# Sixteen heads of a batch scored in one step on four 32-row strips, biases added by GpSimd, and a new order

## The chip, the cores and the metric

One Trainium2 chip, one of its cores. A core has TensorE (PE, matrix products into the eight banks of PSUM), VectorE (DVE), ScalarE (ACT), GpSimd (POOL), SyncE (SP, which issues the DMAs here) and sixteen DMA engines. The metric is the device time of one execution in microseconds; the median of the runs is quoted.

## What is computed

Six blocks, each `x = layernorm(x + block(x))`, over x of 16 batches x 128 positions x 128 channels, all in float32. Three of the blocks are attentions with 16 heads of 8 channels. Cut to what matters here:

```python
# block 1 (stage L): attention with relative positions
scores = (Q @ K^T + gather(Q @ pos_key^T) + gather(K @ pos_query^T)^T) * scale   # per batch and head, 128 x 128
ctx    = softmax(scores) @ V
x      = layernorm(x + (ctx @ Wo^T + bo))
# block 2 (stage R): decayed linear attention on ctx_1024
# block 3 (stage F): fp4-quantized gated FFN of width 352
# block 4 (stage A): causal attention with 64 heads of one channel
# block 5 (stage X): attention with 16 heads, k and v from ctx_1024, a mask and a window
energy = where(mask + window == 0, -1e20, q @ k^T)
x      = layernorm(x + (softmax(energy / sqrt(128)) @ v @ Wo^T + bo))
# block 6 (stages M and E): attention with 16 heads, then a layernorm and eight experts (2 x 256 wide)
```

## The kernel before

All of x stays in SBUF (`X`, 16 batches). The work is a graph of steps named (engine, stage, kind, index), with stages in the order "LRFAXME". `work()` writes down for each step its planned cost, the steps that it comes after, and the buffers that it takes; `Order` then plays the graph and writes one list of steps for each engine. Among the steps that are ready it takes the one of lowest rank, and the rank is made of the batch pair, of the tables `SKEW`, `HASTE` and `EARLY`, and of the longest way that follows. `build` emits each engine's list in that order. An engine works through its list strictly in order, and steps wait for each other by semaphores; so a step that isn't ready holds all that stands behind it on its engine.

Buffers are rings of slots. `T` is the eight PSUM banks (`ps_T0` to `ps_T7`, 128 x 512 float32), which all products share; `S` is the scores in SBUF (`Sb`, 3 slots of 1024), `KX` the expanded keys (2 slots). `RES` and `RE` are residuals before a layernorm.

The three 16-head attentions (L, X, M) share their code. A batch is scored in two units of eight heads, so i = 2j + u for batch j and half u. For each unit:
- `kx` (DVE, L1447) writes the keys four times, each time with all channels but those of one head cleared (`k_by_head`, 128 x 512), with the mask `kmask`.
- `qk` (PE): in stage L first eight transposes of the position term into PSUM (L966), then two products (L969), each with 64 rows of `qT` against 64 rows of `KX`, each for four heads and into a bank of its own. The two use different 64-row strips of the array.
- `pc` (DVE, L1475 in L, L1470 in X) adds the second position term or the mask while it moves a bank of scores to SBUF; `qk` (DVE, L1485) takes the least value of each row; `ex` (ACT, L1222) is the exponential, one instruction for each head; `tr` (PE, L979) transposes four heads, ACT copies them (L1226), `pv` (PE, L988) multiplies with the values. In stage M there is no `pc`: the scores stay in PSUM until their exponentials are done.

Then for each batch: `oN` and `oT` (transposes L997, L1003, with the division on DVE between them), and `oP` (L1014), the output product. The output bias is added in the same bank by a second product, a matrix of ones against the bias (L1015); DVE adds the old x (L1525) and takes the statistics, POOL finishes the layernorm (L1288, L1289, L1296). Stage A has its own scores: `dots` (L1089, L1096), an exponential by ACT (L1246) and `apv` (L1111), which multiplies on four strips of 32 columns and holds two units of `dots` in two slots of `Sb`. The position terms of stage L are made in two long blocks of products (L951), eight batches each, which ACT and DVE serve (L1212, L1435). Stage E multiplies with the experts (L1144, L1156).

## Time and profile before

| | us |
|---|---|
| median of 3 runs | 959.96 (959.70 to 960.72) |
| the profiled execution | 958.51 |
| its span on the core, first to last instruction | 956.6 |
| TensorE busy in it | 874.9 |
| VectorE busy | 689.0 |
| ScalarE busy | 685.3 |
| GpSimd busy | 251.3 |
| mean granted TensorE clock, share of full | 0.976 |

The rows that follow further down come from the profiled execution. "Busy" of an engine is the time covered by at least one of its instructions; matrix products overlap each other, so a group's busy time over its count is less than the mean duration of one. A float32 product shows as two records, so the 192 products of L969 stand as 384. An idle engine that nobody waits for costs nothing.

### The profile page before, as it was taken

What the parts mean: (1) busy time and instruction counts of PE and PEld (TensorE: products, weight loads), DVE (VectorE), ACT (ScalarE), POOL (GpSimd) and SP (SyncE); (2) the same over time, 40 slices, a digit from 0 to 9 for tenths busy, and PEclk for the clock granted to TensorE, in tenths of its full rate; (3) what the DMA queues carried; (4) which work ended last, traced back from release to release, by engine and by line L of the source; (5) the groups of instructions that cost most, each with busy time, mean ns of one, the idle gap of its engine ahead of it and who ended that gap; (6) DMA issues with size and microseconds to landing.
All of it is one profiled execution on the core that took longest, in us unless ns stands there. A gap on an engine that the chain in (4) does not pass through costs nothing.

```text
span 956.6 us, 22832 instructions
## 1 busy us (share of the span) xinstructions
PE 874.9 (91%) x8693; PEld 618.9 (65%) x8693; DVE 689.0 (72%) x1706; ACT 685.3 (72%) x1949; POOL 251.3 (26%) x481
## 2 busy tenths in 40 slices
PE   6999999999977787899899898999999999989996
PEld 5997678987755544555554575655756556657875
DVE  5867787659898988686967699685754678755452
ACT  4566987659652764777877878888776899887542
POOL 0000103002426250443132123651332103333142
PEclk9999999999988996899999999999999999999998
DMA  3000000001101113110202000031020000000000
GB/s 114 2 1 1 2 1 1 1 1 61 30 12 40 25 35 101 31 24 2 52 2 47 8 1 13 2 69 26 7 53 7 2 2 2 1 8 1 8 6 12
DMA packets 27595, 19.39 MB, mean 20 GB/s; under 512 B 17344, under 2 KB 25664, under 8 KB 27232
## 3 DMA queue, kind: packets, MB, share of 16 engines
q1 hardware_dynamic: 27488, 17.93, 7.9%
q8 instruction: 71, 1.16, 0.5%
q14 instruction: 36, 0.29, 0.1%
HBM read 12.94 MB, written 5.18 MB: 19 GB/s over the span
## 4 chain that ended last, share of the span: by engine, by line
PE 63%; DVE 16%; ACT 15%; issue 3%; DMA 1%; POOL 1%; SPq 1%; POOLq 0%; DVEq 0%; ACTq 0%
PE ps_T L951 12%; ACT scores L1222 10%; PE ps_T L969 7%; PE ps_T L979 6%; PE ps_T L1156 6%; PE ps_T L1111 5%; PE ps_T L1144 5%; PE ps_T L988 4%; PE ps_T L1089 2%; PE ps_T L925 2%; PE ps_T L966 2%; ACT weightsT L1226 2%; PE ps_T L1096 2%; DVE scores L1475 2%; DVE least L1485 2%
## 5 line engine op out<-in xcount | busy, mean ns | idle before, releaser
L1288 POOL TENSOR_TENSOR statistics<-statistics,epsilon 128x1 f32<-128x1 f32 x128 | 29.6, 231 | 640.8 <-DVE statistics L1377 640.7
L1222 ACT ACTIVATE scores<-scores,least 128x128 f32<-128x128 f32 x512 | 157.3, 394 | 29.9 <-DVE least L1485 29.6
L1246 ACT ACTIVATE scores<-ps_T 128x512 f32<-128x512 f32 x256 | 135.3, 603 | 43.8 <-PE ps_T L1096 43.5
L979 PE MATMUL ps_T<-weights,scores 128*128 128x128 f32 x768 | 114.3, 285 | 17.7 <-ACT weightsT L1226 6.2
L1226 ACT COPY weightsT<-ps_T 128x512 f32<-128x512 f32 x192 | 105.6, 600 | 24.5 <-PE ps_T L979 23.6
L979 PEld LDWEIGHTS ps_T<-weights,scores 128*128 128x128 f32 x768 | 86.6, 144 | 48.3 <-issue 18.9
L969 PE MATMUL ps_T<-k_by_head,qT 64*128 64x512 f32 x384 | 106.2, 635 | 2.2 <-ACT scores L1222 1.3
L1212 ACT COPY positions<-ps_T 128x512 f32<-128x512 f32 x128 | 74.9, 585 | 45.6 <-PE ps_T L951 45.6
L1447 DVE TENSOR_TENSOR k_by_head<-kT,weights 128x512 f32<-128x512 f32 x96 | 65.1, 692 | 45.5 <-PE ps_T L969 42.7
L1296 POOL TENSOR_SCALAR x<-residual,statistics 128x128 f32<-128x128 f32 x96 | 82.5, 862 | 6.4
L1485 DVE TENSOR_REDUCE least<-scores 128x4 f32<-128x512 f32 x128 | 80.8, 676 | 0.0
L1289 POOL TENSOR_TENSOR statistics<-statistics,minus_half 128x1 f32<-128x1 f32 x128 | 74.4, 581 | 10.0
L1144 PE MATMUL ps_T<-xT,positions 128*128 128x256 f32 x256 | 73.9, 388 | 1.6 <-ACT positions L1254 0.9
L1222 ACT ACTIVATE scores<-ps_T,least 128x128 f32<-128x128 f32 x256 | 70.2, 403 | 4.5 <-DVE least L1485 4.5
L1111 PE MATMUL ps_T<-scores,queries_by_head 128*32 128x512 f32 x512 | 69.2, 611 | 2.4 <-ACT scores L1246 2.1
L1257 ACT ACTIVATE positions<-ps_T,positions 128x256 f32<-128x256 f32 x128 | 58.2, 485 | 11.6 <-PE ps_T L1148 8.2
L951 PE MATMUL ps_T<-queries_by_head,pos_key 128*128 128x128 f32 x512 | 58.7, 276 | 6.3 <-DVE queries_by_head L1435 3.2
L988 PE MATMUL ps_T<-weightsT,values 128*32 128x128 f32 x1536 | 62.2, 284 | 1.1 <-ACT weightsT L1226 0.9
L1525 DVE TENSOR_TENSOR residual<-ps_T,x 128x128 f32<-128x128 f32 x96 | 27.1, 282 | 49.4 <-PE ps_T L1009 30.6
L951 PEld LDWEIGHTS ps_T<-queries_by_head,pos_key 128*128 128x128 f32 x512 | 57.8, 192 | 7.5 <-issue 5.4
L1089 PEld LDWEIGHTS ps_T<-consts_bf 32*128 32x128 bf16 x1024 | 29.5, 94 | 48.4 <-issue 40.5
L1156 PE MATMUL ps_T<-positions 128*128 128x128 f32 x512 | 59.8, 275 | 0.0
(217 smaller groups left out, 1736.3 us busy)
## 6 DMA issues: line engine op xcount, KB each, us to landing
positions<-k_rows SPq DMA_DIRECT2D x32, 72.0 KB
positions<-q_rows SPq DMA_DIRECT2D x32, 72.0 KB
positions<-in_experts SPq DMA_DIRECT2D x1, 2048.0 KB, 9.5
q_rows<-positions SPq DMA_DIRECT2D x8, 192.0 KB
positions<-in_weights SPq DMA_DIRECT2D x1, 1271.5 KB, 6.6
x<-in_x SPq DMA_DIRECT2D x8, 128.0 KB, 4.7
positions<-in_ctx SPq DMA_DIRECT2D x8, 128.0 KB, 2.2
positions<-in_mask SPq DMA_DIRECT2D x8, 128.0 KB, 2.2
```

What stands on the lines that cost most here:

```text
L951: last = mm(o[n // 4][:, S * (n % 4):S * (n % 4) + S], lhsT=(PQ if m else PK)[:, S - 1 - q:2 * S - 1 - q], rhs=QE[:, c % 2, S * n:S * n + ...
L969: last = mm(o[b][:], lhsT=qT[64 * b:64 * b + 64, slot["QT", (s, p)], j % 2, :], rhs=KX[64 * b:64 * b + 64, slot["KX", (s, i)]].rearrange(" ...
L979: last = pe.transpose(o[:, S * n:S * n + S], Sb[:, slot["S", (s, i)], c:c + S], ident)
L988: last = mm(o[32 * quad:32 * quad + 32, 0:S], lhsT=V[:, slot["V", (s, j)], 32 * h:32 * h + 32], rhs=ET[:, slot["ET", (s, i)], S * n:S * n ...
L1111: last = mm(o[32 * strip:32 * strip + 32, :], lhsT=VZ[:, p % 2, j % 2, RG * strip + c // 4, :], rhs=Sb[:, slot["S", (s, n)], 512 * b:512 * ...
L1144: mm(o[:, 0:2 * S], lhsT=ew1[:, S * f:S * f + S], rhs=pairs(xT[:, slot["XT", (s, p)]]), start=True, stop=False, skip_group_check=True)
L1156: last = mm(o[:, 0:D], lhsT=HID[:, f, S * (i % 2):S * (i % 2) + S], rhs=ew2[:, D * f:D * f + D], start=False, stop=f == NF - 1)
L1222: ins = A(dst[:, S * x:S * x + S], src[:, S * x:S * x + S], ACT.Exp, scale=-1.0, bias=least[:, n, 4 * bank + x:4 * bank + x + 1])
L1226: ins = nc.scalar.copy(ET[:, slot["ET", (s, i[0])], 512 * i[1]:512 * i[1] + 512], o[:])
L1246: ins = A(Sb[:, slot["S", (s, i)], 512 * b:512 * b + 512], o[:], ACT.Exp)
L1296: ins = g.tensor_scalar(res if s == "M" else X[:, i, :], res, st[:, n, 6:7], st[:, n, 9:10], ALU.subtract, ALU.mult)
L1485: v.tensor_reduce(least[:, n, 4 * b:4 * b + 4], scores.rearrange("p (h k) -> p h k", h=4), AX.X, ALU.min) \
```

## The change

- **Scores.** A batch is scored in one `qk` step: one `kx` with a four-column mask (DVE), in stage L sixteen transposes in a row, then four products, each with 32 rows of `qT` against 32 rows of `KX`, into four banks. The step takes four of the eight banks at once. The permutation of the rows of Wo and of the value bias that the halves needed is gone.
- **Scores in SBUF.** `Sb` has eight slots of 512, each taken and given back by itself, in place of three of 1024. Stage A's `dots` take two of them for each unit.
- **Biases.** In stages L and X the product with ones is gone. A setup step makes the bias as a full 128 x 128 tile (in L with the value bias folded in), and a new POOL step `xb` adds it to `X` once that batch's x has been transposed; DVE's addition of x waits for it. Stage M keeps its product with ones.
- **Order.** `SKEW`, `HASTE` and `EARLY` have other numbers. The rule that kept the two halves' `kx` together is gone.
- Small buffers move: residuals of stage E, routing scratch and reciprocals of stage A lie in the `positions` area, and the transposed `wdown` takes the place of setup weights once these are used.

```diff
-SLOTS = {"T": 8, "XT": 4, "QT": 4, "KT": 4, "KX": 2, "V": 2, "S": 3, "ET": 2, "PT": 2,
+SLOTS = {"T": 8, "XT": 4, "QT": 4, "KT": 4, "KX": 2, "V": 2, "S": 8, "ET": 2, "PT": 2,
...
-SKEW = 21.1
-HASTE = [-236.9, -197.8, 9, -25.6, -124.8, -82.2, 291.1]
+SKEW = 30
+HASTE = [-103.3, -120.8, -39.5, -115.1, -788.6, -170.5, 319.2]
...
-                        for n, h in enumerate(local_heads(u)):
-                            mm(o[n // 4][:, S * (n % 4):S * (n % 4) + S], lhsT=posb[:, j % OCT, 0, h, :], rhs=ident, is_transpose=True,
-                               start=n % 4 == 0, stop=False, skip_group_check=True)
-                    for b in range(2):
-                        last = mm(o[b][:], lhsT=qT[64 * b:64 * b + 64, slot["QT", (s, p)], j % 2, :],
-                                  rhs=KX[64 * b:64 * b + 64, slot["KX", (s, i)]].rearrange("p h k -> p (h k)"),
-                                  start=s != "L", stop=True, skip_group_check=True)
-                        last.then_inc(T.full_of(uses[b]), 1)
+                        for h in range(H):
+                            mm(o[h // 4][:, S * (h % 4):S * (h % 4) + S], lhsT=posb[:, j % OCT, 0, h, :], rhs=ident, is_transpose=True,
+                               start=h % 4 == 0, stop=False, skip_group_check=True)
+                    for r in range(4):
+                        mm(o[r][:], lhsT=qT[32 * r:32 * r + 32, slot["QT", (s, p)], j % 2, :],
+                           rhs=KX[32 * r:32 * r + 32, slot["KX", (s, j)]].rearrange("p h k -> p (h k)"),
+                           start=s != "L", stop=True, skip_group_check=True).then_inc(T.full_of(uses[r]), 1)
...
-                        mm(o[:, 0:D], lhsT=x, rhs=w(wnames[s][3]), start=True, stop=False)
-                        last = mm(o[:, 0:D], lhsT=w("ones"), rhs=w(wnames[s][4]), start=False, stop=True)
+                        last = mm(o[:, 0:D], lhsT=x, rhs=w(wnames[s][3]), start=True, stop=s != "M")
+                        if s == "M":
+                            for due in T.taken(pe, ("setup", "bo", 0)):
                                 pe.wait_ge(*due)
+                            last = mm(o[:, 0:D], lhsT=w("ones"), rhs=w("M_bo"), start=False, stop=True)
...
+                elif k == "xb":
+
+                    if s == "L":
+                        pool.wait_ge(x_loaded[i // 2], 16)
+                    for due in T.filled(pool, (s, "xT", i)):
+                        pool.wait_ge(*due)
+                    for due in T.taken(pool, ("setup", "bo", 1 if s == "L" else 2)):
+                        pool.wait_ge(*due)
+                    nc.gpsimd.tensor_tensor(X[:, i, :], X[:, i, :], w(wnames[s][4]), ALU.add).then_inc(sigs["biased"].next(step), 1)
...
-                    v.tensor_tensor(KX[:, slot["KX", (s, i)]], kT[:, slot["KT", (s, p)], j % 2, :].unsqueeze(1).to_broadcast([128, 4, S]),
-                                    w("kmask")[:, 4 * u:4 * u + 4].unsqueeze(2).to_broadcast([128, 4, S]), ALU.mult) \
+                    v.tensor_tensor(KX[:, slot["KX", (s, i)]], kT[:, slot["KT", (s, i // 2)], i % 2, :].unsqueeze(1).to_broadcast([128, 4, S]),
+                                    w("kmask").unsqueeze(2).to_broadcast([128, 4, S]), ALU.mult) \
```

Three places show how instructions moved. First, TensorE behind the first block of position products, where the first batches of stage L are scored. L966 (now L968) are the transposes of the position term, L969 (now L971) the products, L979 the transposes of the exponentials, L911 and L936 (now L912 and L937) transposes of x and the value products. Before:

```order
L966 MATMUL ps_T<-weights,positions 128x128 x8
L969 MATMUL ps_T<-k_by_head,qT 128x512 x2
L979 MATMUL ps_T<-weights,scores 128x128 x4
L936 MATMUL ps_T<-weights,xT 128x128 x2
L911 MATMUL ps_T<-weights,x 128x128 x2
L925 MATMUL ps_T<-xT,weights 128x256
L979 MATMUL ps_T<-weights,scores 128x128 x4
```

After:

```order
L968 MATMUL ps_T<-weights,positions 128x128 x16
L971 MATMUL ps_T<-k_by_head,qT 128x512 x4
L937 MATMUL ps_T<-weights,xT 128x128 x2
L912 MATMUL ps_T<-weights,x 128x128 x2
L979 MATMUL ps_T<-weights,scores 128x128 x4
L926 MATMUL ps_T<-xT,weights 128x256 x2
L979 MATMUL ps_T<-weights,scores 128x128 x12
```

Where halves were scored (8 transposes and 2 products), whole batches are (16 and 4), and the first exponentials are transposed after two whole batches in place of three halves.

Second, TensorE in stage X at batches 2 and 3, with the numbers of the banks. L1111 is `apv` of stage A, L1046 the FFN. Before, from the first half of batch 2 on to the first half of batch 3:

```order
L969 MATMUL ps_T6<-k_by_head,qT 128x512
L969 MATMUL ps_T7<-k_by_head,qT 128x512
L936 MATMUL ps_T3<-positions 128x128
L1076 MATMUL ps_T1<-xT,positions 64x128 x4
L1111 MATMUL ps_T0<-scores,queries_by_head 32x512 x4
L969 MATMUL ps_T2<-k_by_head,qT 128x512
L969 MATMUL ps_T4<-k_by_head,qT 128x512
L969 MATMUL ps_T5<-k_by_head,qT 128x512
L969 MATMUL ps_T3<-k_by_head,qT 128x512
```

After, both batches:

```order
L971 MATMUL ps_T2<-k_by_head,qT 128x512
L971 MATMUL ps_T3<-k_by_head,qT 128x512
L971 MATMUL ps_T0<-k_by_head,qT 128x512
L971 MATMUL ps_T6<-k_by_head,qT 128x512
L1111 MATMUL ps_T4<-scores,queries_by_head 32x512 x4
L971 MATMUL ps_T1<-k_by_head,qT 128x512
L971 MATMUL ps_T5<-k_by_head,qT 128x512
L971 MATMUL ps_T7<-k_by_head,qT 128x512
L971 MATMUL ps_T2<-k_by_head,qT 128x512
L1046 MATMUL ps_T3<-wgateT,positions 128x352
```

Two whole batches stand with one `apv` between them, and the last product of the second goes into the bank of the first product of the first.

Third, GpSimd at its start. L1310 is the new `xb`; L1288, L1289 and L1296 are a layernorm. Before:

```order
L1269 MEMSET values 128x1024
L1273 MEMSET values 128x16 x2
L1288 ISA
L1288 TENSOR_TENSOR statistics<-statistics,epsilon 128x1
L1289 TENSOR_TENSOR statistics<-statistics,minus_half 128x1
L1296 TENSOR_SCALAR x<-residual,statistics 128x128
```

After:

```order
L1273 MEMSET values 128x16 x2
L1310 ISA
L1310 TENSOR_TENSOR x<-x,weights 128x128 x12
L1288 TENSOR_TENSOR statistics<-statistics,epsilon 128x1
L1289 TENSOR_TENSOR statistics<-statistics,minus_half 128x1
L1296 TENSOR_SCALAR x<-residual,statistics 128x128
L1288 TENSOR_TENSOR statistics<-statistics,epsilon 128x1
L1289 TENSOR_TENSOR statistics<-statistics,minus_half 128x1
L1296 TENSOR_SCALAR x<-residual,statistics 128x128
L1310 TENSOR_TENSOR x<-x,weights 128x128 x2
```

Twelve of stage L's sixteen additions stand ahead of the first layernorm, the other four between the next ones; the sixteen of stage X stand one or two at a time among later layernorms.

## Rows read from the trace of the kernel before

**Rows 1.** Page, part 1: busy time, share of span, instructions of each engine.
```profile
PE 874.9 (91%) x8693; PEld 618.9 (65%) x8693; DVE 689.0 (72%) x1706; ACT 685.3 (72%) x1949; POOL 251.3 (26%) x481
```

**Rows 2.** Stretches: length, busy time by engine, granted clock, DMA share, GB/s.
```profile
core 0: us, PE busy (x) PEld busy (x) DVE busy (x) ACT busy (x) POOL busy (x), PEclk, DMA share, GB/s
...
80.50:150.00 69.50, 65.56 (x578) 45.02 (x578) 55.49 (x109) 61.07 (x200) 7.73 (x15) 1.00 0.01 2
...
208.00:260.00 52.00, 51.14 (x498) 36.39 (x491) 42.84 (x110) 39.74 (x132) 12.74 (x24) 1.00 0.13 42
260.00:400.00 140.00, 113.38 (x1095) 73.61 (x1094) 118.04 (x330) 80.13 (x238) 49.97 (x95) 0.88 0.16 37
400.00:520.00 120.00, 110.24 (x1295) 62.68 (x1293) 94.32 (x243) 92.03 (x254) 42.36 (x78) 0.97 0.15 30
520.00:600.00 80.00, 72.32 (x637) 48.91 (x635) 67.44 (x153) 63.68 (x207) 18.28 (x32) 1.00 0.02 6
600.00:760.00 160.00, 154.49 (x1994) 96.30 (x1994) 99.73 (x306) 124.34 (x333) 58.70 (x116) 1.00 0.12 25
760.00:885.00 125.00, 118.63 (x1042) 80.86 (x1043) 87.25 (x215) 110.21 (x362) 33.44 (x63) 1.00 0.01 3
```

**Rows 3.** Page, part 4: the chain that ended last, by engine and line.
```profile
PE 63%; DVE 16%; ACT 15%; issue 3%; DMA 1%; POOL 1%; SPq 1%; POOLq 0%; DVEq 0%; ACTq 0%
PE ps_T L951 12%; ACT scores L1222 10%; PE ps_T L969 7%; PE ps_T L979 6%; PE ps_T L1156 6%; PE ps_T L1111 5%; PE ps_T L1144 5%; PE ps_T L988 4%; PE ps_T L1089 2%; PE ps_T L925 2%; PE ps_T L966 2%; ACT weightsT L1226 2%; PE ps_T L1096 2%; DVE scores L1475 2%; DVE least L1485 2%
```

**Rows 4.** Groups of TensorE instructions, shapes apart: busy, mean of one, idle before.
```profile
L969 PE MATMUL ps_T<-k_by_head,qT 64*128 64x512 f32 x384 | 106.2, 635 | 2.2 <-ACT scores L1222 1.3 <-issue 0.8
```

**Rows 5.** Timeline, TensorE, one scoring unit in stage M: start, length, count.
```profile
562.38 1.13 PE L969 MATMUL ps_T<-k_by_head,qT 64*128 64x512 f32 x4
563.44 1.09 PE L979 MATMUL ps_T<-weights,scores 128*128 128x128 f32 x8
```

**Rows 6.** Timeline, TensorE, two scoring units in a row.
```profile
756.16 1.99 PE L969 MATMUL ps_T<-k_by_head,qT 64*128 64x512 f32 x8
758.08 0.33 PE L1119 MATMUL ps_T<-weights,positions 128*128 128x128 f32 x1
```

**Rows 7.** Timeline, TensorE, four products on four column strips (`apv`).
```profile
733.72 1.06 PE L1111 MATMUL ps_T<-scores,queries_by_head 128*32 128x512 f32 x8
734.72 0.40 PE L1089 MATMUL ps_T<-consts_bf 32*128 32x128 bf16 x8
```

**Rows 8.** Timeline, TensorE, `oP` of stage L with its product with ones.
```profile
228.26 0.39 PE L1015 MATMUL ps_T<-weights 128*128 128x128 f32 x2
228.48 0.27 PE L1003 MATMUL ps_T<-weights,heads_out 128*128 128x128 f32 x1
```

**Rows 9.** The stretches of Rows 2 for L969 alone: length, PE busy, PEld busy.
```profile
80.50:150.00 69.50, 18.06 (x64) 4.82 (x64) 1.00 0.01 2
...
208.00:260.00 52.00, 12.42 (x44) 3.31 (x44) 1.00 0.13 42
260.00:400.00 140.00, 9.89 (x36) 2.80 (x36) 0.88 0.16 37
400.00:520.00 120.00, 12.69 (x48) 4.07 (x48) 0.97 0.15 30
520.00:600.00 80.00, 14.38 (x54) 4.12 (x52) 1.00 0.02 6
600.00:760.00 160.00, 10.96 (x40) 3.39 (x40) 1.00 0.12 25
760.00:885.00 125.00, 27.80 (x100) 7.72 (x100) 1.00 0.01 3
```

**Rows 10.** Groups on DVE, ACT and POOL, shapes apart, as in Rows 4.
```profile
L1447 DVE TENSOR_TENSOR k_by_head<-kT,weights 128x512 f32<-128x512 f32 x96 | 65.1, 692 | 45.5 <-PE ps_T L969 42.7 <-ACT kT L1195 2.5
L1222 ACT ACTIVATE scores<-ps_T,least 128x128 f32<-128x128 f32 x256 | 70.2, 403 | 4.5 <-DVE least L1485 4.5
L1299 POOL TENSOR_TENSOR residual<-residual,positions 128x128 f32<-128x128 f32 x16 | 7.3, 458 | 1.3
```

More of the change, by code:

```diff
@@ L141, in work @@
     biased = {"X": []}
-    for i in range(2):
-        a = add("PE", "setup", "bo", i, 0.25, *([w1] if i else [second]), takes=[("T", ("setup", "bo", i))])
-        biased["L" if i else "M"] = [add("DVE", "setup", "bo", i, 0.2, a)]
-        until("T", ("setup", "bo", i), *biased["L" if i else "M"])
+    for i, x in enumerate("MLX"):
+        a = add("PE", "setup", "bo", i, 0.5 if i == 1 else 0.25, w1 if i == 1 else second, takes=[("T", ("setup", "bo", i))])
+        biased[x] = [add("DVE", "setup", "bo", i, 0.2, a)]
+        until("T", ("setup", "bo", i), *biased[x])
     context, masks = [], []
@@ new lines, in heads @@
+            if s == "L":
+                before += [("ACT", "L", "pos", (o, 1, NC - 1, b)) for b in range(2)] + ([("DVE", "L", "kx", j - 1)] if j else [])
+            if s == "X" and j > 1:
+                before.append(("DVE", "X", "kx", j - 2))
+            kx = add("DVE", s, "kx", j, 0.6, *before, takes=[("KX", (s, j))])
+            until("KT", (s, p), kx)
+            v = turn(s, "v", j, 0.23, 0.16, kx, *src, takes=[("V", (s, j))])
+            if s == "X":
+                add("DVE", "X", "cm", j, 0.2, masks[p], ("POOL", "L", "ln", OCT + 3), *([("DVE", "X", "pc", (n, b)) for n in (2 * j - 4, 2 * j - 3) for b in range(2)] if j > 1 else []))
@@ L315, in work @@
             a = add("PE", "A", "dots", i, 0.52, sent, *([("PE", "A", "dots", i - 1)] if i else []),
-                    takes=[("T", ("A", "dots", (i, b))) for b in range(2)] + [("S", ("A", i))])
+                    takes=[(x, ("A", "dots", (i, b))) for b in range(2) for x in "TS"])
             for b in range(2):
@@ L323, in work @@
                     takes=[("T", ("A", "acc", j))] if i % US == 1 else [])
-            until("S", ("A", i), a)
-            until("S", ("A", i - 1), a)
+            for b in range(2):
+                until("S", ("A", "dots", (i, b)), a)
+                until("S", ("A", "dots", (i - 1, b)), a)
             if i % US == US - 1:
@@ L595, in due @@
             yield self.sem, n
-def local_heads(u):
-    return [4 * (n // 2) + 2 * u + n % 2 for n in range(8)]
 def quad_of(unit, b):
```

192 lines of the change are left out of this document (90 added, 102 removed), and 12 rows, old and new, of the table EARLY.

## The prediction

> **What bounds the kernel now.** I read the page's totals first: TensorE is busy for 874.9 us of 956.6, DVE and ACT for 689.0 and 685.3, GpSimd for 251.3 [rows 1]. TensorE is idle for 82 us in all, so it is the first suspect, but busy time alone doesn't say that an instruction taken from it shortens the program. The chain that ended last says more: 63% of it is TensorE, 16% DVE and 15% ACT, and the products that the change rewrites, L969, hold 7% of it [rows 3]. That is 67 us of their 106.2 us [rows 4], or 0.63. The third view is the table of stretches [rows 2], because the limits differ. From 208 to 260 us TensorE is busy for 98% and from 600 to 760 for 97%, with every other engine at 83% or less: these are TensorE's alone. From 80.5 to 150 and from 760 to 885, where attention batches stand densest, TensorE is at 94 and 95% but ACT is at 88% in both: it is right behind. From 260 to 400, where the pipeline through the stages fills, TensorE is at 81%, DVE at 84%, and the granted clock is 0.88, so that part of the time TensorE ran at 1.2 GHz in place of 2.4. From 400 to 520 and from 520 to 600 TensorE has 92 and 90%. The two blocks of position products are not touched by the change, and nothing is expected from them or from the last 70 us, which stage E fills.
>
> **The scoring products.** There are 96 units of two products; 106.2/96 = 1.106 us of busy time each [rows 4]. How the array treats strips shows in three places. One unit alone takes 1.06 us from its start to the start of what follows [rows 5]. Two units in a row take 1.92 us [rows 6], so the second adds 0.86: two 64-row products stream together in 0.86 us, and 0.20 us is the price of starting. Four products of 512 columns on four column strips take 1.06 us, 1.00 to the next start [rows 7], though they are twice as many as in a unit. Four row strips aren't in the trace. The two ends are 1.00 us, as the column strips, and 1.92 us, if only two strips ever overlap; I see no reason for less than 1.00, since one strip's own stream takes most of that, and more than 1.92 would ask that less overlaps than now. I take 1.07, near the column strips, because a row strip reads fewer rows per product than they do and each product has a bank of its own. Then 48 batches cost 51.4 us and 54.8 us of TensorE's busy time goes, 0.516 of what is there. The ends are 58.2 and 14.0 us.
>
> The Trainium skill ("TensorE: Matmul & The Clock Gate", Part 3, measured speedup) gives 3.07 times for four row tiles of 512 columns. With 0.86 us for one stream an estimate by that page is 4 x 0.86/3.07 = 1.12 us a batch and 52.4 us gone, 2.4 us less than above; no row here shows four row tiles.
>
> **The products with ones.** 32 go, 16 in L and 16 in X. One takes 0.22 us to the next start, 228.26 to 228.48 [rows 8], so 7.0 us. They stand in the same stretches as the batches, so I spread them with the products: all removed TensorE work is 54.8 x 1.13 = 61.8 us.
>
> **How much of it reaches the end.** L969's busy time in each stretch [rows 9] times 0.516 x 1.13 = 0.583 is what TensorE loses there: 10.5, 7.2, 5.8, 7.4, 8.4, 6.4 and 16.2 us, in the order of time.
> - 208 to 260 and 600 to 760: TensorE alone bounds them, all comes through: 7.2 + 6.4 = 13.6.
> - 260 to 400, 400 to 520, 520 to 600: the chain's share, 0.63, comes through: 21.6 x 0.63 = 13.6.
> - 80.5 to 150: ACT has 61.07 us of work there and loses none. The highest share that any engine but TensorE reaches in a long stretch is 88%, TensorE's is 98% [rows 2]; I let ACT go to 95%, between the two. Then the stretch can't fall below 64.3 us: 5.2 of the 10.5 come through.
> - 760 to 885: likewise 110.21/0.95 = 116.0 us, so 9.0 of the 16.2.
> Together 41.4 us.
>
> **DVE.** 48 `kx` fewer, 65.1/96 = 0.68 us of busy time each [rows 10], 32.6 us. They are hidden: their line isn't among the chain's, whose last entry is 2% [rows 3], and DVE waited 42.7 us for L969 right before them [rows 10], which means that slots of `KX` and not DVE's time held them. Only where DVE is the busiest engine, 260 to 400, do I count something: 36 records are nine units, so 4.5 `kx` fewer, 3 us, half of it: 1.5 us. Ends 0 and 5 (32.6 times DVE's 16% of the chain). The new layout of `pc` changes neither bytes nor count: nothing.
>
> **GpSimd.** 32 additions of 128x128. The nearest row is the same operation in stage M's layernorm, 458 ns [rows 10]: 14.7 us on an engine that is idle for 705. In L twelve of them stand ahead of any layernorm, while position products run for some 50 us; nothing is queued behind them that is ready. In X each can run as soon as the batch is transposed, long before DVE needs it, which is after scores, exponentials and two products. What it could hold is a layernorm queued behind it, 0.46 us each; with 32 of them between 0 and 14.7, I take 0. If the cover were gone in X alone it would cost 16 x 0.46 = 7.4 us.
>
> **Starts.** At the start of each half of L nothing hides the first step. DVE now begins after 16 transposes and four products, before after eight and two. Eight transposes of that shape take 1.09 us [rows 5]; so 1.1 us later, twice: 2.2 us lost. Between 0 and 2.2 for the second half, which has exponentials of the first to do.
>
> **Slots of scores and the order.** Eight halves are four units, in place of three, so `dots` of stage A can be a pair ahead; where that matters TensorE is already at 97% [rows 2], and I count 0. The new tables move everything a little. I can't price that from the trace; I take 0, with 8 us either way in the range.
>
> **Sum.** 41.4 + 1.5 - 2.2 = 40.7 us. The profiled execution took 958.51 us, so 917.8. The median of the runs is 1.45 us above the profiled one: 919.3, and I forecast 919 us. TensorE would then be busy for about 813 us of 916, 89%, a little less than now.
>
> **Rivals.**
> 1. *TensorE stays as tightly packed as it is.* If the reordering moves ACT's work out of the two dense stretches into the position blocks, all 61.8 us come through: 61.8 + 1.5 - 2.2 = 61.1, so 899 us with the median's offset, 893 to 908. For it: TensorE is the only engine over 90%, and ACT as a whole would be at 76%. Against: ACT's 88% in both dense stretches, and the lower shares from 260 to 600, where TensorE waits for others.
> 2. *ACT is already at its limit in the dense stretches.* If 88% is as far as it goes, 14.2 us of my sum vanish: 26.5 us, so 933 us, 927 to 943. For it: 10% of the chain are its exponentials [rows 3]. Against: PE instructions on the same chain there are many.
> 3. *Only two strips overlap.* Then 14.0 + 7.0 us are removed, a third of the above: 41.4 x 21.0/61.8 = 14.1, less 0.7: 13.4 us, 947 us. For it: no row shows four row strips. Against: [rows 7].
> 4. *Slower: four banks at once.* `qk` needs four of eight banks free, where it needed two, and everything behind it on TensorE stands. In M a bank is freed by its four exponentials, 4 x 0.403 = 1.6 us [rows 10]; the third and fourth banks come 3.2 us after the second. Each batch that waits for them stands up to that long. The order in X puts two batches behind one another with one `apv` between, so the last product of the second waits for DVE to empty the first's bank. The gain is gone at a mean wait of 40.7/48 = 0.85 us a batch. With 1.3 us it would be 62 us lost and 982 us. Against: the rewritten order spaces most batches with other products, and TensorE waited only 2.2 us before L969 in all [rows 4], though two units in a row hold four banks already.
>
> The Trainium skill speaks for this last rival ("TensorEngine Tiling (Array Packing)", Restrictions and Gotchas, PSUM pressure: different row tiles write to different banks) and for the second (Performance Considerations: after a fourfold speedup the copy out of PSUM may become the bottleneck). The trace bears out the first part, two units in a row name four banks; whether the emptying binds, it leaves open.
>
> **Chances and range.** Forecast (908 to 927) 0.45; rival 1 0.25; rival 2 0.18; rival 3 0.06; rival 4 0.06. What leaves out 2 in 10 at most is 893 to 944. A measurement of this kernel tells 0.2%, about 2 us, from no change. Faster by more 0.92, within 0.02 (rivals 3 and 4 both in small part), slower 0.06.
>
> **What would show it.** In the profile after, four products of L971 from start to next start: near 1.07 us if right, 1.9 if rival 3 holds; TensorE busy near 813 us, DVE near 657, GpSimd near 266, ACT unchanged. The idle time before L971: 2.2 us now; over 40 us speaks for rival 4. The stretches that were 69.5 and 125 us: 64 and 116 with ACT at 95%, or as long as before if rival 2 holds. The forecast fails if the granted clock falls with the thinner work on TensorE from 260 to 600, since 10 us more at 1.2 GHz cost 5, or if DVE's addition of x (L1525 before) is seen to wait for `xb`.

## The result, and the profile after

The changed kernel takes 956.19 us (median of 20 runs, 947.44 to 970.61) against 960.17 us for the kernel before beside it; the ratio is 0.9946, 95% interval 0.9925 to 0.9967. It is faster by half a per cent, 4 to 5 us where 41 were forecast, and the time lies outside the range of 893 to 944. The medians are over all executions; the ratios here and below leave out those that ran some per cent longer at a lower clock (two of these 20). The profiled execution took 951.1 us, its span is 949.3. Parts 1 and 4 of its page answer to [rows 1] and [rows 3]:

```profile
PE 841.2 (89%) x8633; PEld 611.6 (64%) x8633; DVE 661.4 (70%) x1659; ACT 685.9 (72%) x1949; POOL 260.9 (27%) x513
...
PE 52%; DVE 20%; ACT 19%; issue 4%; DMA 2%; SPq 2%; POOL 2%; POOLq 0%; DVEq 0%; ACTq 0%
```

The share of TensorE (PE) in the chain fell from 63 to 52%, DVE and ACT rose from 16 and 15 to 20 and 19%. That is the first sign that the limit has moved. The timeline of TensorE shows a scoring step of a batch and what follows it (start, length, line, count):

```profile
79.44 1.14 PE L971 MATMUL ps_T<-k_by_head,qT 32*128 32x512 f32 x8
80.52 1.96 PE L968 MATMUL ps_T<-weights,positions 128*128 128x128 f32 x16
```

From start to next start 1.08 us, and 1.07 on average over the 44 steps that something follows at once: the four strips overlap as forecast. The stretches answer to [rows 2]; the borders of the first lie where this kernel's position blocks end and begin:

```profile
core 0: us, PE busy (x) PEld busy (x) DVE busy (x) ACT busy (x) POOL busy (x), PEclk, DMA share, GB/s
...
79.00:148.00 69.00, 56.75 (x542) 41.63 (x541) 46.34 (x90) 53.80 (x174) 9.27 (x20) 0.95 0.01 2
...
260.00:400.00 140.00, 109.12 (x1111) 74.39 (x1110) 116.03 (x339) 80.78 (x237) 51.76 (x101) 0.85 0.16 39
...
600.00:760.00 160.00, 148.46 (x1908) 90.45 (x1904) 101.57 (x261) 139.53 (x392) 46.05 (x89) 0.98 0.10 19
760.00:880.00 120.00, 111.34 (x1010) 82.03 (x1003) 79.44 (x243) 92.91 (x298) 37.58 (x77) 1.00 0.01 4
```

The first stretch of attention in L took 69.5 us and takes 69.0, although TensorE is busy for 9 us less in it. TensorE is busy for 841 us in all, where 813 were forecast. The groups of TensorE (busy, mean ns of one, then idle time before them and what ended it) show where it now stands. L979, the transposes of the scores, before and after; then L1089, the first products of stage A's scores, before and after:

```profile
L979 PE MATMUL ps_T<-weights,scores 128*128 128x128 f32 x768 | 114.3, 285 | 17.7 <-ACT weightsT L1226 6.2 <-ACT scores L1222 4.6 <-DVE decay_norm L1535 2.1
```

```profile
L979 PE MATMUL ps_T<-weights,scores 128*128 128x128 f32 x768 | 122.0, 299 | 33.9 <-ACT scores L1222 15.0 <-ACT weightsT L1226 8.0 <-DVE residual L1534 3.5
```

```profile
L1089 PE MATMUL ps_T<-consts_bf 32*128 32x128 bf16 x1024 | 44.5, 221 | 1.4 <-ACT scores L1222 0.5 <-ACT weightsT L1226 0.4 <-DMA positions<-q_rows 0.3
```

```profile
L1089 PE MATMUL ps_T<-consts_bf 32*128 32x128 bf16 x1024 | 45.9, 220 | 9.1 <-DMA positions<-q_rows 5.2 <-issue 2.6 <-ACT scores L1246 0.8
```

**The account of the span.** Split by the clock records: TensorE ran at half clock (1.2 GHz) for 46.8 us before, busy in 33.9 of them, and for 86.1 us after, busy in 65.8. I count a busy microsecond at half clock as half a microsecond of work (sixteen transposes that take 1.91 us at full clock take 3.52 at half, as rows further down show). So the work at full clock is 874.9 - 17.0 = 857.9 us before and 841.2 - 32.9 = 808.3 after.

| us | before | after | difference |
|---|---|---|---|
| TensorE's work at full clock | 857.9 | 808.3 | -49.6 |
| lost at half clock | 17.0 | 32.9 | +15.9 |
| TensorE idle | 81.7 | 108.1 | +26.4 |
| span | 956.6 | 949.3 | -7.3 |

I then followed each of TensorE's steps from 60 us on to what released it, with the step's own list of what it waits for. Its idle time before steps for which a PSUM bank came last went from 29.3 to 47.2 us, for a DMA from 0.3 to 9.0, for data of other engines from 30.0 to 30.9. Two suspects follow from this: A's transfer, and four banks at once. But that a bank came last doesn't make the whole wait the bank's. Counted only from the moment when the step's other inputs were there, the waits for banks are about 26 us before and 31 after (in a recount that finds 32 and 49 us of waits that end with a bank). So the banks alone account for some 6 of the 18 us; in the other 12 the step's data wasn't there either. The largest such wait shows it. L1053, the transposes of the FFN's quantized values, stands 6.46 us in the changed kernel and starts at 368.19 (the row is shown with the transfer below). The profile names DVE's addition L1484, which frees its bank; but DVE writes the quantized values just before, and they are done at 367.53:

```profile
366.64 0.89 DVE L1381 TENSOR_TENSOR positions<-positions,block_scales 128x704 f32<-128x704 f32 x1
367.45 2.48 DVE L1484 TENSOR_TENSOR scores<-ps_T,positions 128x512 f32<-128x512 f32 x4
```

The bank cost it some 0.6 us. The kernel before has nearly the same wait, named for the data (before, then after):

```profile
L1053 PE MATMUL ps_T<-weights,positions 128*128 128x128 f32 x32 | 7.5, 323 | 7.5 <-DVE positions L1372 6.7 <-DVE decay_norm L1535 0.8
L1053 PE MATMUL ps_T<-weights,positions 128*128 128x128 f32 x32 | 7.1, 305 | 9.7 <-DVE scores L1484 6.5 <-DVE residual L1534 2.8 <-DVE heads_out L1500 0.5
```

### The profile page after: what moved, and what is told of

It reads as the page before. It is cut to its first block, busy times and chain, and to the rows that moved or that the text cites. A ratio compares the mean times of both kernels' runs of the same rounds, so it can differ in the third digit from the quotient of the medians.

```text
span 949.3 us, 22721 instructions
## 1 busy us (share of the span) xinstructions
PE 841.2 (89%) x8633; PEld 611.6 (64%) x8633; DVE 661.4 (70%) x1659; ACT 685.9 (72%) x1949; POOL 260.9 (27%) x513
## 4 chain that ended last, share of the span: by engine, by line
PE 52%; DVE 20%; ACT 19%; issue 4%; DMA 2%; SPq 2%; POOL 2%; POOLq 0%; DVEq 0%; ACTq 0%
PE ps_T L952 12%; ACT scores L1222 10%; PE ps_T L1144 5%; PE ps_T L979 4%; ACT scores L1246 4%; DVE least L1493 4%; PE ps_T L1111 4%; PE ps_T L988 4%; DVE scores L1484 4%; PE ps_T L971 4%; PE ps_T L1156 3%; ACT weightsT L1226 2%; PE ps_T L968 2%; PE ps_T L1089 2%; PE ps_T L1096 1%
## 5 line engine op out<-in xcount | busy, mean ns | idle before, releaser
L1288 POOL TENSOR_TENSOR statistics<-statistics,epsilon 128x1 f32<-128x1 f32 x128 | 25.8, 202 | 515.3 <-DVE statistics L1386 515.3
L1222 ACT ACTIVATE scores<-scores,least 128x128 f32<-128x128 f32 x512 | 154.0, 392 | 14.2 <-DVE least L1493 14.0
L979 PE MATMUL ps_T<-weights,scores 128*128 128x128 f32 x768 | 122.0, 299 | 33.9 <-ACT scores L1222 15.0
L979 PEld LDWEIGHTS ps_T<-weights,scores 128*128 128x128 f32 x768 | 92.2, 152 | 59.9 <-issue 23.6
L1226 ACT COPY weightsT<-ps_T 128x512 f32<-128x512 f32 x192 | 102.9, 613 | 12.9 <-PE ps_T L979 12.0
L1484 DVE TENSOR_TENSOR scores<-ps_T,positions 128x512 f32<-128x512 f32 x128 | 79.7, 679 | 7.2 <-PE ps_T L971 7.1
L1289 POOL TENSOR_TENSOR statistics<-statistics,minus_half 128x1 f32<-128x1 f32 x128 | 73.0, 570 | 10.0
L1222 ACT ACTIVATE scores<-ps_T,least 128x128 f32<-128x128 f32 x256 | 69.6, 403 | 6.0 <-DVE least L1493 5.9
L988 PE MATMUL ps_T<-weightsT,values 128*32 128x128 f32 x1536 | 65.4, 292 | 6.9 <-ACT weightsT L1226 3.7
L1111 PE MATMUL ps_T<-scores,queries_by_head 128*32 128x512 f32 x512 | 69.0, 611 | 1.1 <-ACT scores L1246 0.4
L1296 POOL TENSOR_SCALAR x<-residual,statistics 128x128 f32<-128x128 f32 x80 | 66.1, 829 | 5.6
L1459 DVE TENSOR_TENSOR k_by_head<-kT,weights 128x512 f32<-128x512 f32 x48 | 32.7, 703 | 49.1 <-PE ps_T L971 32.6
L988 PEld LDWEIGHTS ps_T<-weightsT,values 128*32 128x32 f32 x1536 | 39.1, 114 | 31.0 <-issue 18.1
L971 PE MATMUL ps_T<-k_by_head,qT 32*128 32x512 f32 x384 | 54.8, 639 | 4.2 <-DVE residual L1534 3.4
```

The source lines that it names most:

```text
L971: mm(o[r][:], lhsT=qT[32 * r:32 * r + 32, slot["QT", (s, p)], j % 2, :], rhs=KX[32 * r:32 * r + 32, slot["KX", (s, j)]].rearrange("p h k - ...
L979: last = pe.transpose(o[:, S * n:S * n + S], Sb[:, slot["S", (s, "qk", (i, b))], S * n:S * n + S], ident)
L988: last = mm(o[32 * quad:32 * quad + 32, 0:S], lhsT=V[:, slot["V", (s, j)], 32 * h:32 * h + 32], rhs=ET[:, slot["ET", (s, i)], S * n:S * n ...
L1111: last = mm(o[32 * strip:32 * strip + 32, :], lhsT=VZ[:, p % 2, j % 2, RG * strip + c // 4, :], rhs=Sb[:, slot["S", (s, "dots", (n, b))], ...
L1222: ins = A(dst[:, S * x:S * x + S], src[:, S * x:S * x + S], ACT.Exp, scale=-1.0, bias=least[:, n, x:x + 1])
L1226: ins = nc.scalar.copy(ET[:, slot["ET", (s, i[0])], 512 * i[1]:512 * i[1] + 512], o[:])
```

## The experiments

### The limit: more and fewer products

In the kernel before, its order held, half of the scoring columns are left out:

```diff
-mm(o[b][:], lhsT=..., rhs=KX[64 * b:64 * b + 64, slot["KX", (s, i)]]...)
+mm(o[b][:, 0:256], lhsT=..., rhs=KX[64 * b:64 * b + 64, slot["KX", (s, i)], 0:2]...)
```

> The kernel before, order held, with its scoring products over 256 columns in place of 512 (half of each unit's heads aren't scored and keep what the bank held). The stream of a unit falls from 0.86 to 0.43 us: about 96 x 0.43 = 41 us less on TensorE, near the 55 us that the change takes away, with nothing else touched. The forecast's way of counting (stretch by stretch) expects 25 to 30 us less. Theory 1 (clock): the clock falls below 0.965 and only 10 to 20 us come through. Theory 2 (the new order and the whole-batch step are to blame): the time falls by 25 us or more, since here neither is present.

942.91 us, ratio 0.9832 (0.9797 to 0.9867): 16 us less, within what theory 1 gave; theory 2's 25 and more, by which only the new order and the whole-batch step were to blame, is out. By the clock records TensorE's work at full clock is 38.6 us less, the loss at half clock 9.0 more and the idle time 14.6 more. With nothing else changed, four tenths of what TensorE sheds reach the end. The counterpart, in the changed kernel, issues the scoring products twice:

```diff
+for r in range(4):
+    mm(o[r][:], ..., start=True, stop=True)   # ahead of the real four; in L ahead of the sixteen transposes
```

> The kernel after, order held, each batch's four scoring products issued twice, first for nothing and then as they are: 48 times 0.86 to 1.07 us more on TensorE, 41 to 51 us, result unchanged. If TensorE's time is what sets the end, the time rises by 35 us or more. Theory 2 (waits): the step's products lie beside waits for exponentials, so under two thirds of it shows, 15 to 30 us. Theory 1 (clock): the denser work also raises the granted clock towards 0.97, which gives some 10 us back, so 25 to 35 us; the granted clock tells the two apart.

991.35 us, ratio 1.0334 (1.0285 to 1.0383), 35 us more than the changed kernel for 47 us more busy time, and the clock stays at 0.956. So work added to the new order counts three quarters, while work taken from the old order counted four tenths.

### The clock: idle products in the planned gaps

Idle products (fp32, 128x128, never read) before the steps where the written order leaves TensorE a gap, 312 of them in the changed kernel and 236 in the one before.

```diff
+for _ in range(fillers["PE", s, k, i]):      # at the steps that have any
+    nc.tensor.matmul(o[0][:, 0:D], lhsT=wt1[:, 0:D], rhs=wt1[:, 0:D], start=True, stop=True)
```

> The kernel after, in its own order, with idle products on TensorE: ahead of each of 111 steps before which the order's plan leaves TensorE idle for over 0.35 us, up to twelve float32 products of 128x128 (312 in all, 0.22 us each) go into the bank that the step is about to overwrite. The result is unchanged. Theory 1, the clock: the kernel after loses what it saves because TensorE works less densely and is granted 0.94 to 0.955 of its clock, not 0.976. Then the granted clock rises to 0.98 or more and the time falls by 10 to 20 us, to about 940. Theory 2, the waits: TensorE stands behind exponentials, and the clock is a by-product that costs little because the slow stretches are idle ones. Then the clock may rise, but the time stays within 3 us, or rises by up to 15 us where the plan's idle time isn't the chip's and the idle products are in the way.

974.29 us, ratio 1.0154 (1.0095 to 1.0214).

> The kernel before with the same idle products at its own planned gaps (84 steps, 236 products). A control: before is granted 0.976. Theory 1 (clock) expects a smaller gain than for the kernel after, 0 to 6 us. Theory 2 (waits) expects no gain or a loss of up to 10 us for both kernels alike.

974.41 us, ratio 1.0156 (1.0115 to 1.0198). In both the clock rises (0.955 to 0.967, 0.976 to 0.984 in the profiled executions) and the time with it, by 18 and 15 us, more than either theory gave. By the account above, the loss at half clock shrinks by 5.6 and 4.6 us only, and the fill adds 68 and 47 us of work, of which 34 and 26 lie in idle time that was there. This doesn't say that the clock is free, only that it can't be bought back this way.

### The transfer before stage A's scores

For each pair DVE splits the queries (L1620 is its last instruction), SP stores them in memory (L832), loads the keys' and then the queries' rows into the strips (L845), and `dots` (L1089) begins. SP's queue and TensorE in the changed kernel, pair 1; the splits end at 359.1:

```profile
359.11 1.47 SPq L832 DMA_DIRECT2D q_rows<-positions  x3
360.62 3.12 SPq L845 DMA_DIRECT2D positions<-k_rows  x4
363.78 3.08 SPq L845 DMA_DIRECT2D positions<-q_rows  x4
```

```profile
368.19 1.54 PE L1053 MATMUL ps_T<-weights,positions 128*128 128x128 f32 x6 [6.46 <-DVE scores L1484]
371.37 0.61 PE L1089 MATMUL ps_T<-consts_bf 32*128 32x128 bf16 x8 [1.64 <-DMA positions<-q_rows]
```

12.3 us pass from the end of the splits to the first product, and it waits for the last load. The planner's figure for this way is 8.5: `sent = add("SP", "A", "rows", p, 8.5, ...)`. From the last split to the first `dots`, by pair, in the trace of before: 14.8, 14.7, 13.1, 19.3, 87.9, 17.6, 53.0, 22.1 us; after: 12.8, 12.3, 17.2, 14.5, 12.2, 40.6, 49.0, 12.9. Before, nowhere less than 13.1; the new order puts five of the eight at 12.2 to 14.5, where the planner believed the rows to be there. At three of these TensorE is seen to stand for the query rows, 1.6, 3.0 and 0.6 us: these are the 5.2 us in the row of L1089. I took the two orders as written, with the durations of the trace, 3.6 us more for the rows among them, and followed each step from its predecessors. This is arithmetic and not a run: it gives 958 and 948 us for the two spans (956.6 and 949.3 measured), and with the planner's 8.5 it gives 956 and 932. So by this arithmetic the same missing 3.6 us costs the old order 2 us and the new one 16. The test takes the key loads away:

```diff
-for rows_of, dst, sem_, n in ((t["k_rows"][h], KR[h], ...), (t["q_rows"][h], QR[h], ...)):
+for rows_of, dst, sem_, n in ((t["q_rows"][h], QR[h], ...),):
...
-lhsT=KR[p % 2]
+lhsT=QR[p % 2]
```

> The changed kernel, its order held, without the four loads of stage A's keys from memory into the strips (the queries' strips stand in as both operands, so A's scores are queries times queries; every product has the shape and the place it had). In the changed kernel SP issues the four key loads (3.12 us) between storing and loading the queries, and the last query load lands 12.3 us after DVE has finished the query splits. Theory R: the new order puts A's first scoring products right behind these loads, and where they land late everything behind them on TensorE is late too. Following the new order with the durations of the trace, 1.4 to 2.5 us less at each of the eight transfers is worth 14 to 16 us: 940 us, ratio to the kernel before 0.980. Rival H: the missing gain is only the thinner TensorE (lower clock, idle time spread over many small waits) and no one transfer matters: 0 to 3 us, 953 us or more, ratio 0.993 or more.

939.71 us, ratio 0.9777 (0.9741 to 0.9812), 16.5 us less than the changed kernel by the medians (9.3 less by the two profiled spans). SP's queue, and the group of L1089:

```profile
355.98 1.47 SPq L832 DMA_DIRECT2D q_rows<-positions  x3
358.76 3.12 SPq L845 DMA_DIRECT2D positions<-q_rows  x4
```

```profile
L1089 PE MATMUL ps_T<-consts_bf 32*128 32x128 bf16 x1024 | 45.6, 219 | 1.4 <-ACT scores L1246 0.8 <-DVE heads_out L1522 0.3
```

The query loads start 2.8 us after the first of their stores in place of 4.7, and the wait for them is gone. By the account above, TensorE's work (808.5 us) and its loss at half clock (33.0) are those of the changed kernel; the idle time alone falls, from 108.1 to 98.5 us. The other 7 us by the medians can come in part by the clock: it is 0.953 to 0.961 in the four executions of this run, and 0.935 to 0.956 in those of the changed kernel that its ratio counts. The same edit in the kernel before:

> The same edit in the kernel before, its order held: no key loads, the queries' strips stand in as both operands of A's scoring products. There the first scoring product starts 13 to 22 us after the query splits are done at the pairs where it comes soonest (14.8, 14.7, 13.1, 19.3, 17.6, 22.1), and hardly waits. Theory R: the transfer has slack in the old order; following it with the durations of the trace gives 1.5 us: 958 us, ratio 0.998. Rival H gives the same small number, 0 to 3 us. A gain of 10 us or more would say that the loads cost time by themselves (the DMA engines, SP) in any order, and neither theory would hold.

959.24 us, ratio 1.0002 (0.9988 to 1.0017): nothing. Within that interval, 1 to 2 us either way, the loads cost the old order nothing. The other direction, key loads issued a second time into rows that nothing reads:

```diff
+(t["k_rows"][h], KR[h][ROWS:], k_stored, 48 * (p + 1)),
```

> The kernel before, its order held, with every key load issued a second time into rows of the same strips that nothing reads: the query loads land some 3 us later, so that the queries take about as much longer as the new order has lost of its slack. Theory R: the old order has 1 to 2 us of slack there; with 3 us more it too is bound by the transfer, and following it with the durations of the trace it takes 12 us more: 972 us, ratio 1.013. Rival H: nothing waits for it: 0 to 3 us more, ratio under 1.003.

968.21 us, ratio 1.0091 (1.0067 to 1.0114), 9 us more (12 expected). The first three pairs now take 16.4, 18.8 and 16.3 us, and the old order shows the mark of the new one:

```profile
L1089 PE MATMUL ps_T<-consts_bf 32*128 32x128 bf16 x1024 | 44.7, 222 | 10.0 <-DMA positions<-q_rows 9.1 <-ACT scores L1222 0.5 <-ACT weightsT L1226 0.4
```

> The changed kernel, its order held, every key load of stage A issued a second time into rows that nothing reads; the query loads land some 3 us later, as in the same edit of the kernel before, which cost 8.7 us there. Theory R: the new order has no slack at the transfer, so the same 3 us cost it more: following the order with the durations of the trace, 20 us more than the changed kernel: 976 us, ratio 1.017. Rival H (no one transfer matters): as much as in the old order or less, 0 to 9 us more, ratio under 1.006.

978.0 us in the profiled execution, ratio 1.0195 (1.0165 to 1.0225): 24 us more than the changed kernel by the ratios, where the old order lost 9.

```profile
L1089 PE MATMUL ps_T<-consts_bf 32*128 32x128 bf16 x1024 | 49.2, 234 | 24.6 <-DMA positions<-q_rows 18.9 <-issue 5.2 <-DVE heads_out L1522 0.3
```

Four runs, both directions, two orders: the new order has lost its slack at this transfer. The changed kernel itself wasn't run again beside these runs, so its side of each difference is the ratio of 0.9946 above.

### Two repairs

Rows 6 to 8 of the queries need two of the three splits. SP stores them while DVE makes the third, and the rest follows earlier:

```diff
-for row, n in QUERIES:
-    sp.dma_start(rows_of[:, row:row + n], qsplits[:, 0:n])
+for row, n in QUERIES[1:] + QUERIES[:1]:   # waits for two splits; row 0 for all three
+    sp.dma_start(rows_of[:, row:row + n], qsplits[:, 0:n])
```

> The changed kernel, its order held, everything computed. SP stores the query rows 6 to 8 of stage A, which need only the first two of DVE's three splits, while DVE makes the third; the large store of rows 0 to 5 and with it the eight loads come 1.0 us (two issues of 0.49) earlier. Theory R (A's first scoring products wait for these loads, and all behind them): following the order with the durations of the trace, 1.06 us less at each of eight transfers is worth 11 us on the slowest path, since the wait is shorter than what stands behind it: 945 us, ratio to the kernel before 0.985. Rival: 1 us at each of the three or four places where the wait shows is worth 3 to 4 us: 953 us, ratio 0.993.

952.07 us, ratio 0.9906 (0.9873 to 0.9939). The way from the last split to the first `dots` is 0.6 to 1.1 us shorter at pairs 0, 1 and 4, and the wait of `dots` for the query rows fell from 5.2 to 3.7 us. The gain over the changed kernel, 4 us, is that of the rival and not theory R's 11, and the intervals of the two kernels overlap, so that the gain isn't shown. With tables chosen anew for a transfer of that length:

> As the kernel with the early query rows, with a new order: the three tables that set it chosen again so that, with the transfer at the 12.2 us that the trace shows in place of the planner's 8.5, and the trace's durations elsewhere, the end comes soonest. Theory R: 4 us less than the kernel with the early rows in the old order: 941 us, ratio 0.981. Rival (an order's worth can't be told that closely from one trace's durations): within 3 us of that kernel on either side.

951.6 us, ratio 0.9913 (0.9890 to 0.9936): the same as without them. Theory R's further 4 us didn't come: my arithmetic found the slack of several microseconds, and couldn't tell two orders 4 us apart. These two are the best of the kernels that compute everything, 8 to 9 us below the kernel before.

### Once the transfer is out of the way

> The changed kernel, its order held, without the key loads of stage A and with the scoring products of L, X and M over 256 of their 512 columns (half of the keys' columns are not scored, and A's scores are queries times queries; all other work is done). Against the kernel without the key loads alone (939.7 us) TensorE has 48 x 0.43 = 20.6 us less at full clock. It tells how much of removed TensorE time comes through once the transfer no longer holds the order up. Theory P (about 0.4, as in the old order with half the columns): 8 us less, 931.5 us, ratio 0.970. Rival (0.67, as the prediction took it): 14 us less, 926 us, ratio 0.965.

938.16 us, ratio 0.9757 (0.9731 to 0.9784), against 0.9777 without the cut: 2 us for the 20.6 us of work taken away, and both theories said more (8 and 14). In the profiled executions the mean clock fell from 0.953 to 0.940; at half clock TensorE was busy for 66.0 us and now for 92.1. By the account, 21.2 us of work are gone, 13.0 come back at half clock and 7.4 as idle time. What TensorE sheds in this order comes back as lower clock and waits.

### The biases

```diff
-last = mm(o[:, 0:D], lhsT=x, rhs=w(wnames[s][3]), start=True, stop=s != "M")
+last = mm(o[:, 0:D], lhsT=x, rhs=w(wnames[s][3]), start=True, stop=False)
+if s != "M":
+    last = mm(o[:, 0:D], lhsT=w("ones", 1), rhs=w(wnames[s][4], 1), start=False, stop=True)
```

> The changed kernel, its order held, with the output biases of L and X back on TensorE (32 products of one row with ones after the output products) and without GpSimd's 32 additions to x. TensorE has 7.0 us more, GpSimd 14.7 less. If what a removed product is worth is the share seen in the two runs with more and with fewer scoring products (0.4 to 0.75), the time is 3 to 5 us more, ratio to the kernel before 0.998 to 1.000. If DVE's addition of x waited for GpSimd in the changed kernel, the time is the same or less. Theory R, following the order with the durations of the trace, gives 1 us more, since these products stand mostly in the shadow of other waits: ratio 0.996.

961.44 us, ratio 1.0041 (1.0012 to 1.0070): 5 us more by the medians, 9 by the ratios, for 7.0 us of products, and above the 3 to 5 expected. The move to GpSimd brought at least its share. DVE's addition of x (now L1534) wasn't held up either; none of the waits before it in the changed kernel ends with GpSimd:

```profile
L1534 DVE TENSOR_TENSOR residual<-ps_T,x 128x128 f32<-128x128 f32 x96 | 27.1, 283 | 37.1 <-PE ps_T L1009 20.0 <-PE ps_T L1015 11.7 <-PE ps_T L1062 4.3
```

The arithmetic that had served for the transfer gave 1 us here and missed.

### Banks, DVE and the waits that end with data

DVE's additions in L and X (`pc`), which are what frees the banks there, over 256 of 512 columns:

```diff
-v.tensor_tensor(Sb[:, slot, :]..., T.tile(use)[:]..., x, ALU.add)
+v.tensor_tensor(Sb[:, slot, 0:256]..., T.tile(use)[:, 0:256]..., x[:, 0:2], ALU.add)
```

> The changed kernel, its order held, with DVE's 128 additions of the mask and the position term in L and X (which are also what empties the scores' PSUM banks) over 256 of the 512 columns: half of these terms is left out, and the scores' buffers are set to zero once at the start. DVE has some 35 us less (128 x 0.27), TensorE and ACT nothing. Theory B (TensorE now waits for DVE and ACT to empty the banks that a batch takes four at a time): following the order with the durations of the trace, 11 us less than the changed kernel: 945 us, ratio to the kernel before 0.983. Rival C (TensorE's own time and clock still set the end, as in the kernel before): as much as the same cut gives there, 0 to 4 us: 953 us or more, ratio over 0.991.

948.22 us, ratio 0.9850 (0.9759 to 0.9940): 9 us less than the changed kernel by the ratios, but the ratio rests on three executions (939 to 951 us) and its interval overlaps that kernel's.

> The same cut in the kernel before, its order held: DVE's 128 additions in L and X over 256 of 512 columns, half of these terms left out. Theory B: 4 us less at most, since TensorE is the bound there: 956 us, ratio 0.996. If it gives as much as in the changed kernel (10 us or more), DVE bound the old kernel too, and the cut says nothing about the change.

954.94 us, ratio 0.9949 (0.9923 to 0.9974): 5 us less than the kernel before. The direction is theory B's (9 against 5, where 11 against 4 were expected); at these intervals it isn't shown.

Last, 34 idle products in seven waits whose bank is already free:

> The changed kernel, everything computed, with 34 idle fp32 products of 128x128 (0.21 us each at full clock) before seven of TensorE's steps whose wait of 1.2 to 1.8 us ends with data from ACT or GpSimd while their bank is already free; none of them is longer than the wait it stands in as long as the clock is full. Theory C (the clock falls after these waits, and that is a large part of the loss): the 3.5 us at 1.2 GHz from 92 us on are gone, and 2 to 4 us in all: 953 us, ratio 0.991. Theory B: the fill changes little, 0 to 2 us either way: ratio 0.993 to 0.997.

959.75 us, ratio 1.0007 (0.9984 to 1.0030), 4 to 6 us slower than the changed kernel, against both theories. At the place itself it did what theory C says. TensorE in the changed kernel, and then with the fill:

```profile
89.18 0.63 PE L979 MATMUL ps_T<-weights,scores 128*128 128x128 f32 x4 [1.82 <-ACT scores L1222]
...
91.97 3.52 PE L968 MATMUL ps_T<-weights,positions 128*128 128x128 f32 x16
95.42 1.14 PE L971 MATMUL ps_T<-k_by_head,qT 32*128 32x512 f32 x8
96.65 0.65 PE L988 MATMUL ps_T<-weightsT,values 128*32 128x128 f32 x16
```

```profile
91.22 1.91 PE L973 MATMUL ps_T<-weights,positions 128*128 128x128 f32 x16
93.06 1.14 PE L976 MATMUL ps_T<-k_by_head,qT 32*128 32x512 f32 x8
95.96 0.64 PE L993 MATMUL ps_T<-weightsT,values 128*32 128x128 f32 x16 [1.76 <-ACT weightsT L1231]
```

Without the fill sixteen transposes run at 1.2 GHz, 3.52 us in place of 1.91. With it the scores start 2.4 us earlier, and then TensorE stands 1.76 us for ACT: 0.7 us are left of 2.4. Most of the clock won at this place comes back as waiting for ACT. And from 260 to 400 us the granted clock was 0.80 in place of 0.85, which the fill at other places doesn't explain; over the whole it was 0.948, inside the changed kernel's own spread.

## Why the prediction was wrong, step by step

- **The scoring products: right.** 1.07 us a batch from start to next start on average, as forecast. Rival 3's mechanism is out. The Trainium skill ("TensorE: Matmul & The Clock Gate", Part 3) had given an estimate of 1.12; the measurement decides for 1.07.
- **What they save: mis-sized.** The forecast took 48 times 1.07 us, from start to next start, from the 106.2 us of busy time of [rows 4]. But that busy time holds the tail of each unit's last products, which overlaps with what follows ([rows 5]: 1.13 us, and 1.06 to the next start). In one measure for both, from start to next start the products took 100.1 us before and take 51.8 now, 48.3 less; by their busy time 106.2 and 54.8, 51.4 less. 54.8 were counted. With the products with ones 55.3 us were to go and not 61.8, and at full clock 49.6 went.
- **Products with ones, DVE, GpSimd: right.** 5 to 9 us for the biases against 4.7 counted (7.0 times two thirds); DVE 661.4 us against 657, GpSimd 260.9 against 266, ACT unchanged. DVE's 1.5 us and the 2.2 us of the starts weren't measured by themselves.
- **"Slots of scores and the order ... I take 0": the step that failed first.** The order cost 9 to 17 us at one transfer, more than the 8 us that the range had for it. The reason "I can't price that from the trace" was wrong: the trace of before shows the way from the splits to `dots` and never shorter than 13.1 us, the code plans 8.5, and where the new order places A's scores behind the splits could be read from the order itself.
- **"How much of it reaches the end": mis-sized.** 41.4 of 61.8 us, 0.67, were counted. The old order with half the columns gives 0.4. An estimate from the two: 0.4 of the 49.6 us is 20, and less the 16 us of the transfer 4 are left, which is what was measured; without the key loads the kernel is 21 us below the kernel before. The share of 0.4 is no constant, though: without the transfer's wait the new order gave 2 of 21 us. The chain's share (0.63) says what lay on the longest way, and not what lies just behind it. The stretches taken as TensorE's alone weren't either: from 600 to 760, where the new order has put somewhat other work, TensorE went from 97 to 93% and ACT from 78 to 87%.
- **ACT's limit: TensorE is held by ACT there, but not because ACT is full.** Of the 5.2 us from 80.5 to 150, 0.5 came, and ACT stands at 78% there, far below the 95% I let it reach; from 760 to 880 it is at 77%. TensorE waits for it and it for TensorE in turn. A busy share doesn't show that; the waits before L979 do, 17.7 us and now 33.9, of which 4.6 and now 15.0 end with the exponentials (L1222). Rival 2 (933 us) had the stretch as long as before right, and its ground, an ACT that is full at 88%, wrong. By what holds TensorE it was the nearest; the nearest number, rival 3's 947, belongs to a mechanism that is out.
- **Rival 4, four banks at once: a small price, and not where it was looked for.** Before L971 TensorE waits 4.2 us, nothing like 40. But a step that takes four banks leaves few to those behind it, and the waits that end with a bank grew by 18 us, of which some 6 are the banks' own. L1053 in the rows of the transfer waits 6.46 us for `DVE scores L1484`, whose result it never reads; it wants the bank, and by the account 0.6 us of that wait are the bank's. The Trainium skill ("TensorEngine Tiling (Array Packing)", PSUM Pressure) says that row tiling increases PSUM pressure; the trace agrees, with these 6 us. All of it is read from the trace; no run with the four strips and two banks at a time was made.
- **The clock.** "10 us more at 1.2 GHz cost 5" was named as a way to fail. It was 39 us more, 16 us of loss, and with it the thinner TensorE took back a third of what it had shed.

Sum: of 49.6 us less work, 26.4 went into waits and 15.9 into the clock. Of the waits some 10 are the transfer's, by the run without key loads; some 6 are the banks', by the trace; in the rest the step's data, most of it from ACT and DVE, wasn't there either. What stays open is how far the clock follows from the waits. Nor was the four-strip step run in the old order, or the new order with the old step, so the rest isn't shared out between the two.

## What to carry to other kernels

Where a change rewrites the order, list the long transfers, read from the trace how long each takes from its last input to its first reader, and look how far apart the new order puts the two: a transfer with slack before is a bound after, and a planner's figure 3.6 us short costs nothing until an order is fitted to it. To price work taken from the busiest engine, make one run that takes some of it away in the old order; here it would have said 0.4 at once. And take what goes and what comes in one measure, busy time or start to next start. A wait before an instruction whose named releaser it doesn't read ended with a buffer: count those when a step begins to take more of them, but only from the time at which the instruction's data was there, for the profile names only what came last.

## What the hardware showed that I had not expected

One program has a spread of clocks from one execution to the next, and its time follows: the changed kernel took 947.4 us at a granted clock of 0.956, 956.2 at 0.942 and 960.9 at 0.939. The kernel before stays between 953.8 and 963.1 us, and between 0.965 and 0.979 wherever its clock was recorded. The changed kernel, in which TensorE has more idle time, is less repeatable than the kernel before; that the idle time is the reason isn't shown.
